# Both layer norms of a gated cross-attention and MoE block on ScalarE, with the attention units written out

### What is the reference?

```
x: (32, 64, 128) f32 = 2048 tokens of width 128; ctx of the same shape; 16 heads of 8
norm(x) = (x - mean) / sqrt(var + 1e-5)
q = norm(x) Wq;  k = ctx Wk;  v = ctx Wv
scores = where(token == 0, -1e9, q k^T) / sqrt(8)
x1 = x + tanh(g0) * (softmax(scores) v Wo + bo)
xf = norm(x1)
s = sigmoid(xf Wr^T)                   # 16 experts in 4 groups
combine = top 4 of s + bias in the best 2 groups, weights s / sum * 2.5
out = x1 + tanh(g1) * sum_e combine[:, e] * ((silu(xf Wg_e^T) * (xf Wu_e^T)) Wd_e^T)
```

### What does the change do?

Each normalisation is written as x * rstd + shift, with shift = -mean * rstd. VectorE computes only the shift columns: for the first norm a chunk of x at a time (`shift1`, five instructions in all), for the second one instruction of 128x2 in each unit (`shift2`). ScalarE then makes `xh` and `xh2` by Identity activations with the scale and the bias as columns, two for each norm in each unit. GpSimd's power for the second norm now also waits until the previous `xh2` is made, and `shift2` does too. The hardware loop over steps 3 to 5 is gone on every engine; all steps are written out.

```diff
-LOOP_FROM, LOOP_TO = 3, NU - 2
+        shift1 = sb("shift1", [P, NT])
+        shift2 = sb("shift2", [P, 2])
-        def pipeline(eng, step):
-            for u in range(-1, LOOP_FROM):
-                step(u)
-            with eng.Fori(LOOP_FROM, LOOP_TO) as u:
-                step(u)
-            for u in range(LOOP_TO, NU + 3):
+        def pipeline(step):
+            for u in range(-1, NU + 3):
                 step(u)
 # ScalarE
+            def normalise1(u):
+
+                act.wait_ge(shift1_ready, min(u + 2, len(X_CHUNKS)))
+                if past(u, 0):
+                    act.wait_ge(xk_done, u + 1)
+                for j in range(2):
+                    t = 2 * u + 2 + j
+                    last = nc.scalar.activation(xh[:, j, :], x_all[:, t, :], ACT.Identity,
+                                                bias=shift1[:, t:t + 1], scale=rstd1[:, t:t + 1])
+                last.then_inc(xh_ready, 1)
+
+            def normalise2(u):
+
+                act.wait_ge(shift2_ready, u - 1)
+                if live(u, -3):
+                    act.wait_ge(x2_turned, u - 2)
+                for j in range(2):
+                    last = nc.scalar.activation(xh2[:, j, :], x1_all[:, 2 * u - 4 + j, :], ACT.Identity,
+                                                bias=shift2[:, j:j + 1], scale=rstd2[:, j:j + 1])
+                last.then_inc(xh2_ready, 1)
             def step(u):
                 if live(u, -1):
                     exp_batch(u - 1, 1, 1)
+                if live(u, 1):
+                    normalise1(u)
+                if live(u, -1):
                     probs_out(u - 1, 1, 0)
...
                     nc.scalar.copy(flat(onT[:, :, :]), ps_back[:, 0:UN]).then_inc(onT_ready, 1)
+                if live(u, -2):
+                    normalise2(u)
 # GpSimd
                 if live(u, -2):
                     pool.wait_ge(var2_ready, u - 1)
+                    if live(u, -3):
+                        pool.wait_ge(xh2_ready, u - 2)
                     nc.gpsimd.tensor_tensor(rstd2[:, :], var2[:, :], minus_half[:, 0:2], ALU.pow).then_inc(rstd2_ready, 1)
 # VectorE
-            def layernorm2(u):
+            def shift1_of(c):
+
+                dve.wait_ge(rstd1_ready, c + 1)
+                k = slice(*X_CHUNKS[c])
+                nc.vector.scalar_tensor_tensor(out=shift1[:, k], in0=mv1[:, k, 0], scalar=-1.0, in1=rstd1[:, k],
+                                               op0=ALU.mult, op1=ALU.mult).then_inc(shift1_ready, 1)
+
+            def shift2_of(u):
 
                 dve.wait_ge(rstd2_ready, u - 1)
                 if live(u, -3):
-                    dve.wait_ge(x2_turned, u - 2)
-                for j in range(2):
-                    last = nc.vector.tensor_scalar(xh2[:, j, :], tile_of(x1_all, u - 2, j), mv2[:, j, 0:1],
-                                                   rstd2[:, j:j + 1], ALU.subtract, ALU.mult)
-                last.then_inc(xh2_ready, 1)
+                    dve.wait_ge(xh2_ready, u - 2)
+                nc.vector.scalar_tensor_tensor(out=shift2[:, :], in0=mv2[:, :, 0], scalar=-1.0, in1=rstd2[:, :],
+                                               op0=ALU.mult, op1=ALU.mult).then_inc(shift2_ready, 1)
 
             def step(u):
-                if live(u, 1):
-                    if isinstance(u, int) and u < LOOP_FROM:
-                        dve.wait_ge(rstd1_ready, min(u + 2, len(X_CHUNKS)))
-                    if past(u, 0):
-                        dve.wait_ge(xk_done, u + 1)
-                    for j in range(2):
-                        col = bass.ds(2 * u + 2 + j, 1)
-                        last = nc.vector.tensor_scalar(xh[:, j, :], tile_of(x_all, u + 1, j), mv1[:, col, 0], rstd1[:, col],
-                                                       ALU.subtract, ALU.mult)
-                    last.then_inc(xh_ready, 1)
+                if -1 <= u < len(X_CHUNKS) - 1:
+                    shift1_of(u + 1)
...
-                if live(u, -2) and not step_is(u, NU):
-                    layernorm2(u)
+                if live(u, -2):
+                    shift2_of(u)
...
                 if step_is(u, NU):
                     silu_times_up(0, 1)
-                    layernorm2(u)
```

More of the change, by code:

```diff
@@ L221, in build @@
         chain = sem("chain")
+        shift1_ready, shift2_ready = sem("shift1_ready"), sem("shift2_ready")
         var1_ready, rstd1_ready = sem("var1_ready"), sem("rstd1_ready")
@@ L327, in step @@
                     sp.dma_start(wd_f[:, :, :], a["wdT"].rearrange("(q p) d -> p q d", p=P)).then_inc(ld_wd, 16)
-            pipeline(sp, step)
+            pipeline(step)
             with sp.Fori(0, NG - 1) as g:
@@ L481, in yT_out @@
                 nc.scalar.copy(yT[:, :], ps_yT[:, :]).then_inc(yT_ready, 1)
-            pipeline(act, step)
+            pipeline(step)
             silu(0, FILL)
@@ L605, in _ @@
             pool.wait_ge(ld_tables, 16)
-            pipeline(pool, step)
+            pipeline(step)
             for q in range(FILL - 1, EP):
@@ L973, in step @@
                     last.then_inc(st2_ready, 1)
-                if step_is(u, LOOP_FROM - 1):
-                    dve.wait_ge(rstd1_ready, len(X_CHUNKS))
                 if step_is(u, NU - 2) or step_is(u, NU - 1):
@@ L979, in step @@
                     routing(route1, 4)
-            pipeline(dve, step)
+            pipeline(step)
             def group(g, last):
@@ L1310, in _ @@
             pe.wait_ge(ld_wk, 16)
-            pipeline(pe, step)
+            pipeline(step)
             for q in range(FILL, EP):
```

### What does the profiler show before the change?

One profiled execution on the slowest core, in us unless ns is written; L12 is line 12 of the kernel. 1 busy time (PEld: TensorE's weight loads), 2 busy tenths in 40 slices (PEclk: granted clock), 3 DMA queues, 4 the chain that ended last, 5 costly groups with the idle time before them and its releaser, 6 DMA issues. The chain is left out here.

```text
span 211.6 us, 4505 instructions
## 1 busy us (share of the span) xinstructions
PE 177.5 (84%) x1392; PEld 126.6 (60%) x1392; DVE 180.0 (85%) x479; ACT 110.5 (52%) x227; POOL 103.5 (49%) x92
## 2 busy tenths in 40 slices
PE   0577979759879799797968896799998999999993
PEld 0224556537547466564746665686785888678871
DVE  1878999999797987979989899999999999965752
ACT  2115667536457374675646744278542754465451
POOL 5653839477452445454721106627452745376550
PEclk9999999999999999999999999699999999999999
DMA  4897010100000100000000000000001000100101
GB/s 109 239 360 266 25 29 25 29 25 0 28 25 2 47 0 25 25 6 25 3 0 3 0 2 5 0 0 0 0 2 50 0 0 0 50 0 0 53 0 50
DMA packets 9055, 7.96 MB, mean 38 GB/s; under 512 B 592, under 2 KB 8528, under 8 KB 9040
## 3 DMA queue, kind: packets, MB, share of 16 engines
q1 hardware_dynamic: 8608, 7.45, 11.2%
q10 hardware_dynamic: 432, 0.33, 0.8%
HBM read 6.72 MB, written 1.05 MB: 37 GB/s over the span
## 5 line engine op out<-in xcount | busy, mean ns | idle before, releaser
L546 POOL TENSOR_TENSOR hid_lo<-hid,hid_hi 128x512 fp32r<-128x512 f32 x31 | 40.2, 1299 | 42.4 <-ACT hid_hi L475 42.4
L553 POOL TENSOR_TENSOR k_exp<-kT,tables 128x1024 f32<-128x1024 f32 x15 | 30.1, 2007 | 30.7 <-DVE kT L899 20.1
L1037 PE MATMUL ps_scores<-k_exp,q_blk 128*128 128x512 f32 x64 | 34.2, 616 | 0.0
L352 ACT ACTIVATE probs<-s_sub 128x512 f32<-128x512 f32 x32 | 20.2, 631 | 19.3 <-DVE s_sub L663 19.2
L475 ACT CAST hid_hi<-hid 128x512 fp32r<-128x512 f32 x32 | 19.7, 617 | 16.8 <-DVE hid L824 16.8
L467 ACT ACTIVATE silu_g<-ps_scores 128x512 f32<-128x512 f32 x32 | 19.0, 597 | 15.1 <-PE ps_scores L1067 14.6
L815 DVE TENSOR_TENSOR gu<-silu_g,ps_scores 128x512 f32<-128x512 f32 x32 | 21.8, 681 | 4.7 <-PE ps_scores L1067 4.6
L824 DVE TENSOR_TENSOR hid<-gu,ps_pT 128x512 f32<-128x512 f32 x32 | 21.7, 681 | 2.9 <-PE ps_pT L1093 2.1
L663 DVE TENSOR_TENSOR s_sub<-ps_scores,s_max 128x512 f32<-128x512 f32 x32 | 22.0, 689 | 1.8 <-DVE s_max L654 0.6
L654 DVE TENSOR_REDUCE s_max<-ps_scores 128x8 f32<-128x512 f32 x32 | 21.9, 683 | 1.9 <-PE ps_scores L1037 1.8
L1019 PEld LDWEIGHTS ps_pT<-tables,probs 128*128 128x128 f32 x128 | 15.2, 142 | 8.6 <-issue 7.4
(11 more groups left out here) (137 smaller groups left out, 390.6 us busy)
## 6 DMA issues: line engine op xcount, KB each, us to landing
ctx_k<-in_ctxT SPq DMA_DIRECT2D x8, 128.0 KB, 2.4
ctx_v<-in_ctxT SPq DMA_DIRECT2D x8, 128.0 KB, 2.3
keys_tok<-in_itok SPq DMA_DIRECT2D x1, 896.0 KB, 9.2
out_x<-y_out SPq DMA_DIRECT2D x3, 256.0 KB, 2.3
wg_f<-in_wgT SPq DMA_DIRECT2D x1, 512.0 KB, 5.2
wu_f<-in_wuT SPq DMA_DIRECT2D x1, 512.0 KB, 6.0
expert_rows_f<-in_c_expert_rows SPq DMA_DIRECT2D x1, 512.0 KB, 6.7
wd_f<-in_wdT SPq DMA_DIRECT2D x1, 512.0 KB, 7.7
```

Source lines behind the costliest of these rows:

```text
L352: nc.scalar.activation(probs[:, j, 512 * b:512 * b + 512], flat(s_sub[:, j, HH * b:HH * b + HH, :]), ACT.Exp, scale=SM_SCALE).then_inc(pro ...
L546: nc.gpsimd.tensor_tensor(hid_lo[:, q % RING, :], hid[:, q % 2, :], hid_hi[:, q % RING, :].bitcast(F32), ALU.subtract).then_inc(hid_lo_rea ...
L553: nc.gpsimd.tensor_tensor(k_exp[:, j, :, :, :], kT[:, j, :, :].unsqueeze(2).broadcast_to([P, 2, HH, S]), head_mask[:, :].unsqueeze(1).unsq ...
L1037: nc.tensor.matmul(ps[j][:, b, :], q_blk[:, j, b, :], flat(k_exp[:, j, b, :, :]), start=False, stop=True).then_inc(scores_done, 1)
```

### How fast was the old version?

| | before |
|---|---|
| time, median of 3 runs | 214.32 us (213.63 to 214.56) |
| span of the profiled execution | 211.6 us |
| VectorE (DVE) busy | 180.0 us, 85% |
| TensorE (PE) busy | 177.5 us, 84% |
| ScalarE (ACT) busy | 110.5 us, 52% |
| GpSimd (POOL) busy | 103.5 us, 49% |
| mean granted TensorE clock | 0.992 |

### What was predicted before the run?

It took alternating DVE and PE to bound the attention units, stalled norm pairs on DVE holding PE back. About 5 us (steady and last units), 4 (units one to three) and 0.5 (drain) made 9.5, trimmed to 9: 205.3 us, range 201.5 to 210.3.

### Faster or slower?

The edit saved 6.6% of the run time.

The changed kernel takes 200.09 us, median of 4 (199.84 to 200.44), against 213.97 us (213.58 to 214.56): ratio 0.9339, 95% interval 0.9302 to 0.9375, faster by 6.6%. The profiled execution took 200.44 us with a span of 198.6 us.

A forecast was written before the change was run, and what follows sets the result against it.

The forecast's parts named there:

- TensorE's gap ahead of turning o_tok closes: Attention units: without the L840 pair on DVE, o_tok is ready when PE ends its previous matmuls, closing PE's 1.48 us gap.
- The scores' maximum: Attention unit: without the second norm's pair on DVE, s_max starts at about 82.9 instead of waiting until 84.55.
- A steady unit gives 1.1 us, 0.4 us being given back behind ScalarE: Three steady attention units: 1.1 us gained in each, with about 0.4 us of PE's closed gap lost again behind ACT.
- TensorE's 11.43 us of work is the next floor: Steady attention unit: once the 1.48 us gap closes, PE's busy time of 11.43 us would be the next limit.
- Units one to three give about 4 us: Early units, filled by DVE and holding stalled first-norm pairs: gains of 1 + 1.2 + 2 us, about 4 us.
- The last unit gives 1.7 us, the drain 0.5 us: End of kernel: 1.7 us from the last unit with a stalled pair, about 0.5 us from one beside hid_lo.
- Writing the loop out gives nothing: Hardware loop written out as separate steps: put at nothing in the sum.
- Four activations cost ScalarE 1.1 us a unit: ACT, each unit: four 128x128 activations near 260 ns each, about 1.1 us, with room as ACT is busy 7.56 of 12.93.
- the fear that its in-order waits would make the kernel slower: Rival: in-order norms on ACT delay PE's inputs 1.1 us in each of ten units; about 216 us; slower given 0.06.
- 0.5 us was trimmed: Whole kernel: the summed gain of 9.5 us was trimmed to 9 before giving 205.3 us.

### Why the prediction named the right cause and two thirds of what it was worth

The forecast was 205.3 us, range 201.5 to 210.3; the kernel took 200.09 us (213.97 us before). Direction and mechanism held, the size was too small, and the time lies outside the range.

The main cause of the 13.9 us is that the normalisations were stretched on VectorE beside a GpSimd instruction: a pair that takes 0.6 us alone took 2.2 us behind kT, in five of the units, while k_exp ran on GpSimd, and a pair of the first norm took 1.6 to 1.8 us in three early units, beside other work of GpSimd. In a steady unit the stretched pair held back the scores' maximum and o_tok, and so TensorE. With the same pair left on VectorE and only moved ahead of kT it took 0.60 us, and the kernel 206.2 us, against 213.2 us with it at its old place (attention units written out in both, the kernel before at 215.0 us). With that norm alone on ScalarE it took 203.3 us, 9.9 us less; with the first norm alone there it took 209.4 us, 3.8 us less. And 0.67 us of other VectorE work, not stretched, put at the pair's old place in the changed kernel left the three steady units at 34.70 us against 34.73.

Point by point:

- **TensorE's gap ahead of turning o_tok closes: right.** It was 1.48 us and is gone. The scores' maximum, though, does not start 0.9 us behind the start of kT, as was said, but 1.30 us behind it, since it then waits 0.81 us for TensorE's scores.
- **A steady unit gives 1.1 us, 0.4 us being given back behind ScalarE: too small.** Three such units gave 4.30 us instead of 3.3. With only the second norm on ScalarE a unit fell from 12.45 us (written out) to 11.26, so 1.2 us; both norms there give back 0.2 us, not 0.4 (11.46 us); and 0.48 us came off by writing the loop out. Of that, 0.31 us lay in the gap ahead of turning o_tok (1.48 against 1.17 us), which the norm's move closes in any case.
- **TensorE's 11.43 us of work is the next floor: not where it was put.** TensorE did become the limit, but at 11.15 of 11.26 us. Its busy time itself fell: to 11.26 us with only the loop written out and the gap still there, and to 11.15 us with the second norm on ScalarE as well. So the busy time that one kernel shows in a unit is no exact floor for another.
- **Units one to three give about 4 us: this was the largest miss.** The stretch from the first kT to the fifth gave 5.7 us, where 1, 1.2 and 2 us (4.2, taken as 4) had been counted. In the unit in which both pairs were stretched (2.18 and 1.84 us) I counted 2 us, half of the 4.0; it gave 3.34 us, from 13.80 to 10.46. TensorE was idle for 3.2 of those 13.80 us and for 0.2 of the 10.46, so most of VectorE's delay came back. The second norm alone, with the loop written out, brought that unit to 11.58 us, and the first norm the other 1.1. With both norms on ScalarE and the loop kept it took 10.88 us, so up to 0.4 of the 3.34 us may be the loop's and 2.9 us the norms'.
- **The last unit gives 1.7 us, the drain 0.5 us: nearly right in sum.** From the last kT to the end, which holds both, the kernel gained 2.5 us.
- **Writing the loop out gives nothing: wrong by itself, harmless in the sum.** Done alone it gave 1.5 us (ratio 0.9931, 0.9900 to 0.9963). With both norms on ScalarE, putting the loop back cost nothing that could be measured (0.9345 against 0.9339).
- **Four activations cost ScalarE 1.1 us a unit: right, by luck.** The price of one was too low: each takes 0.48 us, not the 0.26 us of the 64x128 copy that it was taken from, which has no column operands; a pair takes 0.86 us. But neighbouring instructions overlap on ScalarE by about 0.1 us each (a pair begun at 65.11 us stands until 65.99, and the next instruction begins at 65.89), which was not counted, and its busy time in a steady unit rose from 7.57 to 8.69 us, by 1.1 us. It had the room, and the fear that its in-order waits would make the kernel slower did not come true.
- **The start was left out of the sum.** Its VectorE pair took 1.86 us, and 0.5 us is gained there. At the first kT much of this is the arrival of a table of constants, which came 0.5 us earlier in the execution profiled after; at the second kT the four kernels measured with the first norm on ScalarE are ahead of the four with it on VectorE by 0.3 to 0.9 us. And 0.5 us was trimmed for no reason in the rows.

The sum closes: 9.5 us of terms, plus 1.7 in the early units, 1.0 in the three steady ones, 0.3 behind the last kT, 0.5 at the start, make 13.0 us of span. The medians differ by 0.9 us more than the spans: the execution profiled before was among the faster ones (its span of 211.6 us and the 1.8 us that a time stands above its span make 213.4), the one after the slowest of four.

The failed step is thus one of size, the term for units one to three: about 4 us was counted and 5.7 measured. Most of the miss is the unit where both pairs were stretched, at 2 us where 3.34 us came back, though TensorE had 3 us of idle time there to take it up. The steady units' term was too small as well (3.3 against 4.30 us).

Still open: the 2.9 us between the second norm moved on VectorE (206.2 us) and the same norm on ScalarE (203.3 us). Their steady units are equal (11.25 and 11.26 us). The traces put 2.4 us of it in the drain, between ScalarE's write of the first group's combination weights and that of the second's (24.8 us against 22.4). The pair is still stretched there once, to 1.63 us, but no run took that apart.

### What carries over to other kernels?

Before pricing an instruction by its mean, look at its shortest and longest execution: two VectorE instructions of 0.34 us that stand at 2 us are a collision, and moving them in the engine's own order may bring much of what moving them to another engine brings (here 7.0 us against 9.9). Then read from the unit how long the engine behind it is idle; if that is near the delay, count most of the delay and not half (here 3.3 of 4.0 us with 3.2 us of idle time). Work that is in no one's way costs nothing (the 0.67 us of filler in a steady unit), and in a stretch that waits for its engine most of it is paid (1.6 to 2.2 of 2.7 us behind the last kT).

### What did the runs show of the hardware?

- A VectorE tensor_scalar of 128x128 f32 from SBUF to SBUF took 0.34 us alone and up to 1.99 us beside a GpSimd tensor_tensor; it ended 0.08 us behind it, and the profile counts the whole as busy. The Trainium skill ("SBUF — State Buffer", SBUF: two separate sides) describes the pair of ports that VectorE's two-port modes and GpSimd share as an exclusive lock, held for a whole instruction; the trace agrees: the first of the pair began 0.26 us before k_exp and took its 0.34 us, the second, begun with k_exp, took 1.99 us and ended with it.
- The other instruction need not read anything: at the start of the kernel two tensor_scalars took 1.60 and 1.80 us beside a GpSimd memset of 128x2048.
- Not everything on VectorE is held so: bn_stats of an SBUF tile of the same size took 0.28 us beside k_exp, and the maximum of the scores, which reads PSUM, 0.69 us in either place.
- A scalar_tensor_tensor with two SBUF inputs took 0.15 us at 128x2 with GpSimd idle, and 0.73 us at 128x6 when it fell beside a k_exp, ending with it.
- An Identity activation of 128x128 with scale and bias columns takes 0.48 us on ScalarE, and beside k_exp it took no longer than elsewhere (477 to 497 ns over 32 of them).
- A turn of the hardware loop took TensorE 0.16 us: 0.41 us instead of 0.25 from the last matmuls of a step to the first of the next. Taking the loop away gave 0.48 us a pass while VectorE was the limit, and about 0.2 us a pass when TensorE was.
